# Layer-1 experts: all 16 experts' weights kept in SBUF, 72 units of two single-expert 128-row tiles, up weights copied by ScalarE and VectorE, down weights read at a register's address

## What was changed

All 16 experts' weights are held in one SBUF tensor `W` of 96 KB per partition, loaded once, in 16 DMAs of 768 KB, inside phase_d: experts 0 to 7 when the last query projection is done, 8 to 15 when the last matmul of scores by values is. To make room, many tensors of phase_bc and phase_d become pieces of `W`, and some small ones pieces of others. The lists are cut into tiles of 128 rows, at most 144 of them, and a unit is two tiles, each with an expert of its own: 72 units. The table at the end of phase_d has 144 entries instead of 80. Since the weights of a tile lie at an address known only at run time, ScalarE copies the first half of its up weights and VectorE the second half into a fixed buffer `ws`; the down matmuls read `W` at an address from a register that TensorE loads. The up matmuls are 16 of 128 columns instead of 8 of 256. Rows come in two DMAs per unit; tile 0 of each unit adds to one accumulator, tile 1 to the other, and each add waits for that of the unit before. The gates take four small VectorE operations that work on both tiles, where one operation took a scalar of the unit.

```diff
@@ phase_d, sync @@
+                def fill(experts):
+                    for x in experts:
+                        e.dma_start(W[:, 1536 * x:1536 * x + 1536], D["exp1"][x]).then_inc(filled[x], 16)
 ...
+                    if piece == "square" and k == 3 and b == 7:
+                        e.wait_ge(pe.sem, pe.at(("pv", 127)))
+                        fill(range(8, 16))
 ...
+                            e.wait_ge(pe.sem, pe.at(("q", 31, 1, 1)))
+                            e.wait_ge(c_q[3].sem, c_q[3].at(("q", 31, 1)))
+                            fill(range(8))
@@ phase_d, vector, table() @@
-                    e.tensor_tensor(hit, tab[:, 0, :].unsqueeze(2).to_broadcast([128, 80, 16]), wide(cnt[:, 2, :], 80),
+                    e.tensor_tensor(hit, tab[:, 0, :].unsqueeze(2).to_broadcast([128, 144, 16]), wide(cnt[:, 2, :], 144),
                                     ALU.is_ge).then_inc(dve.sem, dve.tick())
@@ phase_e @@
-            T = 79
+            T = 72
-            we = sb("we", [128, 3, 1536])
+            we = W[:].rearrange("p (x c) -> p x c", x=16)
+            ws = sb("ws", [128, 2, 2, 1024])
+            def expert(e, t, a):
+                k = 2 * t + a
+                return e.value_load(ti[0:1, 1, k:k + 1], min_val=0, max_val=15)
+
+            def part(x, c0, n):
+                return we[:, bass.ds(x, 1), c0:c0 + n].rearrange("p o c -> p (o c)")
@@ pool @@
-                    if t >= 2:
-                        e.wait_ge(c_a[t % 2].sem, c_a[t % 2].at(("add", t - 2)))
                     for a in range(2):
-                        e.indirect_dma_start(acc2[t % 2], bass.IndirectOffsetOnAxis(to[:, t % 8, a:a + 1], 0),
+                        if t:
+                            e.wait_ge(c_a[a].sem, c_a[a].at(("add", t - 1)))
+                        e.indirect_dma_start(acc2[a], bass.IndirectOffsetOnAxis(to[:, t % 8, a:a + 1], 0),
                                              ob[:, t % 4, a, :], None, compute_op=ALU.add
@@ tensor @@
-                    e.wait_ge(c_w[t % 3].sem, c_w[t % 3].at(("weights", t)))
                     e.wait_ge(act.sem, act.at(("xT", t)))
+                    e.wait_ge(act.sem, act.at(("left", t)))
+                    e.wait_ge(dve.sem, dve.at(("right", t)))
 ...
-                                e.matmul(p[:, 256 * m:256 * m + 256], we[:, t % 3, c0:c0 + 128], xT[:, t % 2, k, :],
+                            for a in range(2):
+                                at = 256 * m + 128 * a
+                                for k in range(2):
+                                    e.matmul(p[:, at:at + 128], ws[:, t % 2, a, 512 * k + o + 128 * m:512 * k + o + 128 * m + 128],
+                                             xT[:, t % 2, k, 128 * a:128 * a + 128],
 ...
                     for a in range(2):
+                        x = expert(e, t, a)
                         for k in range(2):
                             e.matmul(p[:, 256 * a:256 * a + 256], hm[:, t % 2, k, 128 * a:128 * a + 128],
-                                     we[:, t % 3, 1024 + 256 * k:1280 + 256 * k], start=(k == 0), stop=(k == 1)
+                                     part(x, 1024 + 256 * k, 256), start=(k == 0), stop=(k == 1)
@@ scalar; vector has right(t), the same with tensor_copy and columns 512 to 1023 @@
+                def left(t):
+                    if t >= 2:
+                        e.wait_ge(pe.sem, pe.at(("up", t - 2, 256)))
+                    for a in range(2):
+                        e.activation(ws[:, t % 2, a, 0:512], part(expert(e, t, a), 0, 512), ACT.Copy
+                                     ).then_inc(act.sem, act.mark(("left", t)))
```

More of the change, by code:

```diff
@@ L155, in consts @@
     c["zero0"] = np.zeros((1, 256), np.float32)
-    c["place"] = (2 * p[:, None] + np.arange(2)[None]).astype(np.float32)
-    tiles = np.zeros((3, 80), np.float32)
-    tiles[0] = np.arange(80)
+    c["place"] = p[:, None].astype(np.float32)
+    tiles = np.zeros((3, 144), np.float32)
+    tiles[0] = np.arange(144)
     tiles[1, 0:16] = 4096 * np.arange(16)
-    tiles[2, 0:16] = 256 * np.arange(16)
+    tiles[2, 0:32] = 128 * np.arange(32)
     c["tiles"] = np.tile(tiles[None], (128, 1, 1))
@@ L1458, in phase_bc @@
             hT = sb("hT", [128, 2, 512])
[L1459 to L1462, removed]
+            QK = W[:, 20480:22528].rearrange("p (m t) -> p m t", m=4)
+            Vt = W[:, 22528:24576].rearrange("p (y i d) -> p y i d", y=2, i=4)
+            P = W[:, 7168:9216].rearrange("p (i t) -> p i t", i=4)
+            PT = W[:, 9216:11264].rearrange("p (i t) -> p i t", i=4)
             tc = sb("tc", [128, 512])
@@ L1466, in phase_bc @@
             oT = sb("oT", [128, 2, 512])
-            tmp = sb("tmp", [128, 2, 256])
-            gbp = sb("gbp", [128, 256])
-            tw = sb("tw", [128, 16, 4])
+            tmp = W[:, 11264:11776].rearrange("p (i d) -> p i d", i=2)
+            gbp = W[:, 11776:12032]
+            tw = W[:, 12032:12096].rearrange("p (g k) -> p g k", k=4)
             gb = hT0[:, 1, :, :].rearrange("p k (a d) -> p (k a) d", d=256)
@@ L2013, in phase_bc, with phase_d @@
                     (RT, RU, RD, R))
-        def phase_d(ctx, tally, ti, tt, first):
+        def phase_d(ctx, slots, owner, tally, ti, tt, first):
             def sb(n, shape, dt=F32):
                 return sbt(ctx, "d_" + n, shape, dt)
-            lnw, wk, wv, wq, y2, h, hT2 = first
-            rope = sb("rope", [128, 2, 2, 512])
+            lnw, wk, wv, wq, y2, h, hT2, W = first
+            rope = W[:, 7168:9216].rearrange("p (s w t) -> p s w t", s=2, w=2)
             cmask = sb("cmask", [128, 512], BF16)
@@ L2030, in phase_d @@
             HT = sb("HT", [128, 2, 512])
[L2031 to L2035, removed]
+            tr_ = W[:, 9216:11264].rearrange("p (s w t) -> p s w t", s=2, w=2)
+            rr = W[:, 11264:12288].rearrange("p (s t) -> p s t", s=2)
+            q = W[:, 12288:16384].rearrange("p (a c f t) -> p a c f t", a=2, c=2, f=2)
+            kd = W[:, 16384:20480].rearrange("p (c g t) -> p c g t", c=2, g=4)
+            vt = W[:, 20480:24576].rearrange("p (y j t) -> p y j t", y=2, j=4)
             ef = sb("ef", [128, 7, 2, 512])
-            nm = sb("nm", [128, 7, 2])
-            zz = sb("zz", [128, 7, 2])
-            zr = sb("zr", [128, 7, 2])
+            soft = sb("soft", [128, 3, 7, 2])
+            nm, zz, zr = soft[:, 0], soft[:, 1], soft[:, 2]
             tf = sb("tf", [128, 12, 512])
@@ L2044, in phase_d @@
             topi = sb("topi", [128, 4, 8], U32)
-            topf = sb("topf", [128, 4, 4])
-            ge = sb("ge", [128, 4, 4])
+            topf = owner[:, 64:80].bitcast(F32).rearrange("p (i k) -> p i k", k=4)
+            ge = owner[:, 80:96].bitcast(F32).rearrange("p (i k) -> p i k", k=4)
+            pf = ge
             gz = sb("gz", [128, 2, 4])
             one = sb("one", [128, 4, 4, 16])
[L2049 to L2058, removed]
+            hot = owner[:, 32:64].bitcast(BF16).rearrange("p (i e) -> p i e", e=16)
+            rk = slots[:].bitcast(F32).rearrange("p (i e) -> p i e", e=16)
+            pos = owner[:, 0:32].bitcast(U32).rearrange("p (s m) -> p s m", s=2)
+            tab = wv[:, 0, 0:432].rearrange("p (a t) -> p a t", a=3)
+            cnt = wv[:, 0, 432:512].rearrange("p (a e) -> p a e", a=5)
+            lte = wv[:, 1, 0:256].rearrange("p (a e) -> p a e", a=16)
+            spare = ef[:].rearrange("p a r t -> p (a r t)")
+            tl = spare[:, 4608:5040].rearrange("p (a t) -> p a t", a=3)
+            cmp = spare[:, 0:2304].rearrange("p (t e) -> p t e", e=16)
+            many = spare[:, 0:512].rearrange("p (t e) -> p t e", e=32)
+            hit = spare[:, 2304:4608].rearrange("p (t e) -> p t e", e=16)
             pe, dve, act, pool_ = sig("d_tensor"), sig("d_vector"), sig("d_scalar"), sig("d_pool")
@@ L2501, in after, with reduced, wide @@
                         table()
-                def reduced(out, a, b, op):
+                def reduced(out, a, b, op, temp):
                     n = out.shape[1]
                     chain(e, dve)
-                    e.tensor_tensor(cmp[:, 0:n, :], a, b, op).then_inc(dve.sem, dve.tick())
+                    e.tensor_tensor(temp[:, 0:n, :], a, b, op).then_inc(dve.sem, dve.tick())
                     chain(e, dve)
-                    e.tensor_reduce(out, cmp[:, 0:n, :], AX, ALU.add).then_inc(dve.sem, dve.tick())
-                def wide(v, n):
-                    return v.unsqueeze(1).to_broadcast([128, n, 16])
+                    e.tensor_reduce(out, temp[:, 0:n, :], AX, ALU.add).then_inc(dve.sem, dve.tick())
+                def wide(v, n, m=16):
+                    return v.unsqueeze(1).to_broadcast([128, n, m])
                 def table():
                     e.wait_ge(c_b.sem, c_b.at("table"))
+                    e.wait_ge(pe.sem, pe.at(("tr", 255)))
                     chain(e, dve)
                     e.tensor_tensor(cnt[:, 0, :], tally[:], tab[:, 1, 0:16], ALU.subtract).then_inc(dve.sem, dve.tick())
```

(101 more changed lines are left out.)

15 lines of the change are left out of this document (8 added, 7 removed).

## The computation

```python
h = _rms(x, ff_ln_w)
logits = h @ wg
topv, topi = jax.lax.top_k(logits, 4)
gate = jax.nn.softmax(topv, -1)
weights = zeros_like(logits).at[bidx, sidx, topi].set(gate)      # (8, 512, 16)
a = jax.nn.silu(einsum('bsd,edh->bseh', h, w1)) * einsum('bsd,edh->bseh', h, w3)   # 256 -> 256
y = einsum('bseh,ehd->bsed', a, w2)
x = x + einsum('bsed,bse->bsd', y, weights)      # then x0 + gb * x
```

## Baseline

| what | us |
|---|---|
| median time of 3 runs | 4804.72 |
| span of the profiled execution (its own time) | 4817.8 |
| TensorE busy, whole span | 4180.9 (87%) |
| VectorE busy / ScalarE busy / GpSimd busy | 3262.8 / 1926.9 / 1459.5 |
| stretch 4300 to 4500 us: TensorE busy, matmul records | 190.83, 923 |
| same stretch: VectorE / ScalarE / GpSimd busy | 70.70 / 41.01 / 96.86 |
| same stretch: DMA share, GB/s, granted clock | 0.87, 232, 0.99 |
| weights of one unit (`e_we`), issue to landing, median of 79 | 5.1 |

### Profiler output for the unedited kernel

The page is one execution under the profiler, slowest core; times in us unless marked ns, Lnnn a source line. Parts: engine busy times, 40 slices in busy tenths (PEclk is TensorE's granted clock), DMA queues, the critical chain, the costliest instruction groups (busy, mean ns, idle before and its releaser), DMA issues.

```text
span 4817.8 us, 68819 instructions
## 1 busy us (share of the span) xinstructions
PE 4180.9 (87%) x22595; PEld 2504.9 (52%) x22595; DVE 3262.8 (68%) x9188; ACT 1926.9 (40%) x4463; POOL 1459.5 (30%) x1241
## 2 busy tenths in 40 slices
PE   5788888888888996998868899999999989969996
PEld 3444444444444543775534445554455545548885
DVE  7878788878787883567746586777767686643334
ACT  1253435343434443322225455555555555521211
POOL 0000000000000001334015564546555564635553
PEclk7899899899999998999989999999999999989998
DMA  5112121212211114872127421212111111138998
GB/s 116 23 29 43 23 42 27 38 27 40 39 31 27 31 16 139 264 211 78 44 74 100 71 59 34 61 34 59 46 46 54 44 56 40 47 95 234 236 237 238
DMA packets 322027, 380.04 MB, mean 79 GB/s; under 512 B 161126, under 2 KB 237182, under 8 KB 320542
## 3 DMA queue, kind: packets, MB, share of 16 engines
q1 hardware_dynamic: 275610, 301.62, 24.1%
q0 software_dynamic: 41952, 72.71, 8.3%
q10 hardware_dynamic: 4112, 1.32, 0.2%
HBM read 233.95 MB, written 94.77 MB: 68 GB/s over the span
## 4 chain that ended last, share of the span: by engine, by line
PE 60%; DVE 26%; DMA 5%; ACT 3%; issue 3%; SPq 2%; POOL 2%; DVEq 0%; ACTq 0%; POOLq 0%
DVE a_mm L1239 7%; PE PS L2245 6%; PE PS L2260 5%; PE PS L2273 5%; PE PS L2290 5%; PE PS L2756 4%; PE PS L2303 3%; PE PS L833 3%; DMA e_we<-in_exp 3%; PE PS L773 2%; PE PS L2765 2%; PE PS L1724 2%; PE PS L800 2%; DVE PS L2569 2%; PE PS L636 2%
## 5 line engine op out<-in xcount | busy, mean ns | idle before, releaser
L1239 DVE TENSOR_REDUCE a_mm<-PS 128x2 f32<-128x384 f32 (+4 forms) x1152 | 673.4, 610 | 237.4 <-PE PS L777 235.8
L970 ACT ACTIVATE a_PT<-PS 128x512 f32<-128x512 f32 x896 | 514.3, 602 | 631.1 <-PE PS L811 410.4
L2642 POOL TENSOR_TENSOR d_ef<-d_ef,d_zr 128x768 f32<-128x768 f32 (+3 forms) x512 | 641.0, 1261 | 394.8 <-DVE d_zr L2578 392.6
L2351 ACT ACTIVATE d_ef<-PS,d_nm 128x128 f32<-128x128 f32 (+3 forms) x1024 | 530.5, 525 | 404.3 <-DVE d_zr L2578 347.8
L2569 DVE CUSTOM_DVE_ANT_0 PS<-PS,d_cmask 128x128 f32<-128x128 f32 (+3 forms) x1024 | 482.0, 512 | 275.2 <-PE PS L2260 273.3
L1425 POOL DMA_INDIRECT list<-a_tok,slots x64 | 63.1, 985 | 1620.9 <-ACT a_PT L970 1414.2
L2260 PE MATMUL PS<-d_k,d_q 64*128 64x128 f32 (+3 forms) x2048 | 421.9, 490 | 79.3 <-ACT d_ef L2351 61.1
L773 PE MATMUL PS<-a_K,a_Q 96*128 96x192 bf16 (+4 forms) x2048 | 425.0, 286 | 67.0 <-DVE a_mm L1239 33.4
L2273 PE MATMUL PS<-ident,d_ef 128*128 128x128 f32 x2560 | 392.2, 290 | 33.6 <-POOL d_ef L2642 32.3
L2273 PEld LDWEIGHTS PS<-ident,d_ef 128*128 128x128 f32 x2560 | 282.9, 145 | 236.8 <-issue 100.6
L773 PEld LDWEIGHTS PS<-a_K,a_Q 80*128 80x128 bf16 (+1 forms) x2048 | 181.9, 104 | 379.0 <-DVE a_mm L1239 105.8
(11 more groups left out here) (378 smaller groups left out, 7689.3 us busy)
## 6 DMA issues: line engine op xcount, KB each, us to landing
e_we<-in_exp SPq DMA_DIRECT2D x79, 768.0 KB, 5.1
bc_big<-in_exp SPq DMA_DIRECT2D x96, 384.0 KB, 4.8
d_q<-d_rr SPq DMA_DIRECT2D x512, 64.0 KB, 2.0
e_xg<-xrow SPq DMA_DIRECT2D x79, 265.0 KB, 5.2
d_k<-d_rr SPq DMA_DIRECT2D x256, 64.0 KB, 2.0
a_Q<-scr SPq DMA_DIRECT2D x384, 32.0 KB
yrow<-bc_ob SPq DMA_DIRECT2D x48, 256.0 KB, 5.3
scr<-a_qsp SPq DMA_DIRECT2D x24, 384.0 KB, 3.0
```

The lines of the kernel that those rows point to most:

```text
L970: e.activation(PT[:, 4 * (n % 2) + q4, :], RS.of(("exp", n, q4))[:, :], ACT.Exp, scale=S0).then_inc(act.sem, act.mark(("exp", n, q4)))
L1239: e.tensor_reduce(mm[:, i % 2, kind, c:c + len(gs)], RP.of(("top", b, u, kind, gs[0]))[:, 0:len(gs) * n].rearrange("p (g k) -> p g k", g=l ...
L2351: e.activation(ef[:, n % 7, r, 0:nk], S.of(("exp", n))[:, r, 0:nk], ACT.Exp, scale=-1.0, bias=nm[:, n % 7, r:r + 1], accum_out=zz[:, n % 7 ...
L2642: e.tensor_tensor(ef[:, n % 7, :, 0:nk], ef[:, n % 7, :, 0:nk], zr[:, n % 7, :].unsqueeze(2).to_broadcast([128, 2, nk]), ALU.mult).then_in ...
```

## Timing with the edit

Run time went down by 0.98%.

The changed kernel takes 4761.82 us (median of 4 runs, 4755.52 to 4769.71), the kernel before 4806.02 us (4803.37 to 4810.49) in the same comparison: a ratio of 0.9902, 95% interval 0.9882 to 0.9923. It is 44 us faster by the medians, and by the interval of the ratio between 37 and 57 us.

The account below looks back on a forecast made before the run. TensorE and weight transfers were taken as nearly level in the last phase; 47 us less there, about 7 us given back before it, leaves about 40 us: 4765 us, 4738 to 4800 in 8 cases of 10.

Parts of the forecast that it names:

- TensorE bounds the phase, with 5.63 us of work in a unit, and late weights stretch it: Last phase before the change: 6.05 us per unit, 5.63 us TensorE work, 0.42 us mostly waiting for expert weights.
- The up matmuls cost the same at twice the number: Last phase, TensorE: 32 narrower up-matmul records per unit again take 3.46 us, about 0.108 us each.
- Register loads and address arithmetic add 0.35 us per unit: Last phase, TensorE: two register loads and address arithmetic per unit leave an estimated 0.35 us not hidden.
- the 478 us: Last phase before the change, from 4297.34 us to its last add at 4775.70 us, 79 units.
- the product 72 times 5.98: Last phase after the change: 72 units of 5.98 us make 431 us, 47 us less than 478.
- The copies fit into idle time: Last phase: the weight copies fit into idle ScalarE and VectorE time; no time added.
- Table and start-up give back about 7 us: Before the last phase: the larger table and the new start-up copies cost about 7 us.
- The fills land under the routing tail: Before the last phase: loading the resident weights is hidden under the routing tail; no time added.
- The strongest way to slower, the chain of adds: Last phase: accumulators take adds every unit; issue atop landing makes units 6.95 us, end about 4834 us; slower overall: chance 0.11.
- The 6.95 us of the prediction: Last phase: unit time if 1.56 us of add issue came on top of 5.1 us; phase 500 us.

## Afterwards

### Why the prediction was right

Predicted were 4765 us, between 4738 and 4800; measured are 4761.8 us. The main cause of the gain is that the phase spends seven units less, and that no unit waits for weights any more. Of the kernel before, 72 instead of 79 units alone took 39.6 us off the last phase, leaving the streamed weights out alone took 23.0 us off, both together 62.8 us; less the 8.6 us that narrower up matmuls cost, that is 54.2 us, and the changed kernel's phase is 54.6 us shorter. Up matmuls of 128 columns give back 8.6 us, shown by undoing them in the changed kernel, and the routing tail some 4 us, most of it beside the larger table, by the timelines.

- *TensorE bounds the phase, with 5.63 us of work in a unit, and late weights stretch it.* Right. With the stream left out no period after the first two was above 5.62 us. The prediction put 0.42 us per unit to "mostly that wait", 33 us in all; it was 23 us, 0.31 us per unit. The other 10 us were the first two units and the drain after the last one, which stay in both kernels: an average over a whole phase contains its ends.
- *The up matmuls cost the same at twice the number.* Nearly right: 3.57 us instead of 3.46. The step rested on a row where 16 records of 16 columns with full weight loads took 1.86 us, "about 0.11 us a record at most". That is no bound: 1.86/16 is 0.116 us, and back to back the same records took 1.69 us, 0.106 each. The measured record of 128 columns took 3.57/32 = 0.112 us, where half a record of 256 columns is 0.108. The nearer row was in the same chain: four transposes of 128 columns in 0.44 us, 0.11 us each, by which the up matmuls are 3.52 us. The 0.11 us left out of each unit is 8 us in 72.
- *Register loads and address arithmetic add 0.35 us per unit.* Wrong in size, measured as nothing: the unit is exactly the sum of its matmuls and transposes, and the kernel with wide up matmuls and all its register loads reached 5.62 us, the same as the kernel of before without its stream, which has none on TensorE. The phase took 424 us, not the predicted 431: 25 us less by this step, 8 us more by the one above, and 10 us more by the ends of the phase, which the 478 us held and the product 72 times 5.98 did not.
- *The copies fit into idle time.* Right: ScalarE was busy 81 of 200 us and VectorE 110, between 4400 and 4600 us, and TensorE never waited for them.
- *Table and start-up give back about 7 us.* Right in sign, 4.0 us in size, but by another way. The start-up copies were done at 4305.5 us, before the rows of the second unit let the up matmuls begin (4306.0 us), and the table was ready before the last scatter. By the timelines its operations held up GpSimd's scatters, whose sum grew by 3.4 us; no run shows it apart.
- *The fills land under the routing tail.* Right: the first transposes of the phase wait for rows only. (Half of the fills was issued at 4191 us, the other half at 4252 us.)
- *The strongest way to slower, the chain of adds.* It did not bind: an add landed in 3.8 us, counted from the start of its issue, once the weight traffic was gone, so the 1.56 us of issue did not come on top. (The 6.95 us of the prediction is also 0.3 us more than the two terms it names, 5.1 + 1.56.) The worry was about a real mechanism. With the same traffic put back beside the changed kernel, adds landed in 5.9 us, longer than a unit, and the chain of adds stretched the phase by 31 us in the traced execution, the time by some 25 us by the ratios. Taking the traffic out of the kernel before gained as much: 25 us by the medians, 23 us of its phase. So the weight traffic cost about the same in either kernel, by late weights in one and by late adds in the other. Whether the old order of the adds would have been cheaper under traffic is not shown.

The near hit of the forecast is partly luck. It expected 47 us less in the phase and 7 us given back, 40 us in all; the traces show 54.6 less and 4.0 given back, 50 us in all, and the medians 44 us, a difference inside the interval of the ratio (37 to 57 us). In the phase 25 us too much for register loads stood against 8 us too little for the up matmuls and 10 us of the phase's ends.

### What to carry to other kernels

Where one engine bounds a loop that always runs its full count, rounding is time: tiles of 128 rows instead of 256 cut the units that are always run from 79 to 72, and that was the larger part of the gain. Price narrower matmuls by a row of the same width, not by half of a wide one: four transposes of 128 columns in 0.44 us would have given 3.52 us for 32 records, where half of the wide ones gave 3.46 us and 3.57 us was measured. When a loop's traffic falls, look at which dependences may then be tightened, and before adding traffic to a loop look at the transfers that wait for one another: here adds that landed in 5.9 us held up a loop of 5.74 us, and adds that landed in 3.8 us did not.

### What the hardware showed that was not expected

- TensorE read its own expert number from SBUF twice per unit and used it as an address without any visible cost: with these reads and wide up matmuls a unit took 5.62 us, without them 5.62 us.
- An indirect DMA's issue on GpSimd took 0.96 us beside VectorE's tensor_reduce. When it started while a tensor_tensor of 1280 or 2304 elements ran, it ended 0.84 us after that operation and took 1.48 us, or 2.34 to 2.88 us.
- The landing of a 128-row add went with the DMA load. In the kernel before it was 5.7 us in the median at a DMA share of 0.91, and 3.8 us at 0.64 with the weight stream left out; in the changed kernel 3.8 us at 0.63, and 5.9 us at 0.93 with the stream put beside it.
- The view of waits understated how late the weights came: it gave TensorE 14.0 us of waits for weights in 24 places, while the periods of 76 units sum to 450.7 us, 23.6 above 76 times 5.62, and taking the stream away gave back 23.0 us.
